# Two-layer graph attention on one core: layer-1 value products of a step split around the second head's scores

## The chip, the core and the metric

The program runs on one core of one Trainium2 chip. The metric is the device time of one execution in microseconds, as the median of several runs. The engines are TensorE (PE in the profile; its weight loads stand apart as PEld), VectorE (DVE), ScalarE (ACT), GpSimd (POOL) and SyncE (SP), which here only issues transfers. Each takes its own instructions in the order in which they are written, and semaphores order them among each other.

## What is computed

A residual network of two layers on 4096 nodes with 512 features. Layer 0 is additive graph attention with 8 heads; layer 1, which the change touches, is masked dot-product attention with 8 heads of 64:

```python
h = jnp.maximum(_layernorm(x, axis=-1), 0.0)
keys    = jnp.einsum('nj,hjk->hnk', h, Wks)
queries = jnp.einsum('nj,hjk->hnk', h, Wqs)
values  = jnp.einsum('nj,hjk->hnk', h, Wvs)
atts = jnp.einsum('hqk,hmk->hqm', queries, keys) / key_dim ** 0.5
atts = atts - 1e+16 * (1.0 - adj)[None, :, :]
atts = jax.nn.softmax(atts, axis=-1)
x = x + jnp.einsum('hqm,hmk,hko->qo', atts, values, Wo)
```

## The kernel before

The program runs layer 0 first (two functions), then the projections of layer 1, then `layer1_attention`, which is all that the change touches. In it the 4096 query rows are cut into 8 blocks of 512 (`nb`). In a block the 8 heads go as 4 pairs (`hp`), and in a pair the 4096 keys go in 32 steps of 128 (`mb`). So there are 8 x 4 x 32 = 1024 steps, and each handles two tiles of 128 keys x 512 queries, one for each head of the pair (`x` = 0, 1). Tiles are counted by `t`: tile 2 x step + x.

What one step does for a tile:

- **Scores** (`scores`, TensorE): a matmul of 512 columns for the main part (L1575), one for a rest and a row of maxima (L1576), and one that adds the mask (L1578), into one of three PSUM banks `sc`. Of every four tiles one, the second head's of an odd `mb`, has its mask added by VectorE instead (L1517), and then lacks L1578. A tile's scores wait until ScalarE has done with the tile three before it, which used the same bank.
- **Exponentials** (ScalarE): twice from the same bank, once in fp32 (`PF`, L1369, ring of 4) and once rounded to fp16 (`PH`, L1373, ring of 8). The second signals `s_P`.
- **Low half** (GpSimd, L1328): `PL` = `PF` - `PH`, so that high and low half together carry the fp32 value.
- **Products** (`products`, TensorE): for both tiles of the step that lies `LAG` = 2 steps back, 16 matmuls with the high half `PH` (L1596 with 65 columns, L1598 with 64) and 8 with the low half `PL` (L1606, 65 columns), all into the two PSUM banks `acc`, one per head. At their end `s_used` is raised.

Beside this each step of `mb` = 2 to 28 does two or three **guards** (64 in a pair) for the next pair: a matmul of 512 columns into one of two banks `gd` (L1559), of which VectorE takes the masked row maximum (L1430). A guard's matmul waits for VectorE's work on the guard two before it (`s_gm`). Steps 4, 7, 10, 12, 15, 18, 20, 23, 26 and 28 have three, the others two. On TensorE the first guard of a step stands behind the first head's scores, the second behind the second head's scores, the third behind the products. On VectorE the order is: first guard, the mask of the second head's tile if the step is odd, the other guards. Steps 29, 30, 31, 0 and 1 have none.

Between two pairs the banks `acc` must be emptied. The last products of a pair are done in step 1 of the next pair. At step 2 ScalarE copies `acc[0]` (L1351), behind the exponentials of step 1's tiles and ahead of those of step 2, and VectorE copies `acc[1]` (L1448). The products of step 2 are the first into the emptied banks, and wait for both copies (`s_ac`, `s_acv`). VectorE divides by the sums at step 3 (L1454, L1456), TensorE turns the result (L1615, step 5), VectorE splits it at step 7 (L1462, L1464), and in the first pair of the next block TensorE multiplies with `Wo` (L1622). In the third and fourth pair VectorE also makes the next block's mask, in 32 pieces (L1414).

The order of all this is written out by hand in `body` of each engine. The statement of the order on TensorE before the change is `scores(.., 0)`, first guard, `scores(.., 1)`, second guard, `products`, third guard, rest.

Of the kernel before, what the change touches and what calls it, by code (L numbers as in the profile page):

```python
# [1050 lines left out]
def layer1_attention(nc, T, DR):  # L1051
# [66 lines left out]
    with ExitStack() as ctx:  # L1118
# [422 lines left out]
        def _(pe):  # L1541
# [7 lines left out]
            def guard(it, nxt, gi, count, blk):  # L1549
                par = nxt % 2  # L1550
                s, x, c = gi // (2 * MC), gi // MC % 2, gi % MC
                if gi == 0:
                    pe.wait_ge(s_Q[nxt], blk * 96 + 96)
                if s == 0 and x == 0 and c % (MC // GROUPS) == 0:
                    pe.wait_ge(s_KA[par][c // (MC // GROUPS)], count * 64 + 64)
                if gi >= 2 or not isinstance(it, int):

                    pe.wait_ge(s_gm, it * GUARDS + (gi - 1))
                nc.tensor.matmul(gd[gi % 2][:, :], QA[:, nxt, x, s * P:(s + 1) * P], KA[:, par, x, c * QB:(c + 1) * QB],  # L1559
                                 start=True, stop=True).then_inc(s_G, 1)  # L1560
# [17 lines left out]
                    mm = nc.tensor.matmul(bank, idm[:, :], MT[:, mb, :], start=False, stop=True)  # L1578
                mm.then_inc(s_S, 1)

            def products(nb, step):
                hp, mb = divmod(step, NT)
                if mb == 0:

                    pe.wait_ge(s_ac, nb * HP + (hp + 1))
                    pe.wait_ge(s_acv, nb * HP + (hp + 1))
                if mb % PER == 0:
                    pe.wait_ge(s_V[mb // PER], nb * (16 * HP) + 16 * (hp + 1))

                pe.wait_ge(s_P, nb * TILES + (CREDIT + 2 * step + 2))  # L1590
                first, last = mb == 0, mb == NT - 1
                for x in range(2):
                    t = 2 * step + x
                    for s in range(SUB):
                        rows = PH[:, t % H_RING, s * P:(s + 1) * P]
                        nc.tensor.matmul(acc[x][:, s * K:(s + 1) * K], rows, V[:, mb, x, 0:K],  # L1596
                                         start=first and s == 0, stop=False, skip_group_check=True)
                        nc.tensor.matmul(acc[x][:, s * K:s * K + D], rows, V[:, mb, x, VL:VK],  # L1598
                                         start=False, stop=False, skip_group_check=True)

                for x in range(2):
                    t = 2 * step + x
                    own = by_pool(t)
                    pe.wait_ge(s_lowp if own else s_low, nb * SPLITS[own] + (PER_RING[own] + split_count(t)))
                    for s in range(SUB):
                        mm = nc.tensor.matmul(acc[x][:, s * K:(s + 1) * K], PL[:, t % H_RING, s * P:(s + 1) * P], V[:, mb, x, 0:K],  # L1606
                                              start=False, stop=last, skip_group_check=True)
                mm.then_inc(s_used, 1)
# [30 lines left out]
            def body(nb, first):  # L1639
                for hp in range(HP):  # L1640
                    for mb in range(NT):
# [15 lines left out]
                        scores(nb, hp, mb, 0)  # L1657
                        for gi in guards[:1]:
                            guard(it, nxt, gi, count, blk)
                        scores(nb, hp, mb, 1)  # L1660
                        for gi in guards[1:2]:
                            guard(it, nxt, gi, count, blk)
# [1 line left out]
                            crow(it)  # L1664

                        if step >= LAG:
                            products(nb, step - LAG)
                        elif not first:
                            products(nb - 1, step - LAG + STEPS)
                        for gi in guards[2:]:  # L1670
                            guard(it, nxt, gi, count, blk)
                        if hp:
# [4 lines left out]
            for nb in range(NB):  # L1677
                body(nb, nb == 0)
            for step in range(STEPS - LAG, STEPS):
                products(NB - 1, step)  # L1680
            for mb in range(NT):
                finish(NB - 1, HP - 1, mb)

# [54 lines left out]
```

## Time and profile before

| | us |
|---|---|
| median of 3 runs | 4757.16 (4754.87 to 4759.1) |
| the profiled execution's own time | 4749.95 |
| its span, from the first to the last instruction | 4748.2 |

The 1024 steps of layer 1 run from 2107 to 4742 us of the span. A row of a timeline has the start, the duration, the engine, the line, the operation and the tile written and those read; behind a bracket stands the idle time ahead of it and what ended it. Durations of matmuls are modelled and overlap, so TensorE's real pace is the distance between two starts, and its waits are the distances that are longer than the same pair's elsewhere. In this trace about a third of the records of L1578 are missing among the matmuls (the weight loads of the same line are all there), which leaves holes of one matmul in a timeline.

### The profile page before, as it was taken

The numbers are of one execution on the slowest core, as the hardware profiler recorded it, in microseconds if no ns is written. First come the engines' busy times: TensorE is split into PE (matmuls) and PEld (weight loads), VectorE is DVE, ScalarE is ACT, GpSimd is POOL, SyncE is SP. The second block draws the span as 40 slices with busy tenths as digits, with TensorE's granted clock in tenths as the row PEclk, the third lists the DMA queues.
The fourth block names the chain that finished last, engine by engine and source line by source line (L and its number), as shares of the span: only waits on it lengthen the run. The fifth ranks groups of instructions, "written<-read, shape, count | busy, mean of one in ns | idle before, by whom it ended". The sixth has DMA issues, their size and how long they took to land. (4 is left out here: it accounts for less than half of the span.)

```text
span 4748.2 us, 116365 instructions
## 1 busy us (share of the span) xinstructions
PE 4406.2 (93%) x42765; PEld 2133.6 (45%) x43276; DVE 3713.2 (78%) x7749; ACT 3083.7 (65%) x5769; POOL 3452.3 (73%) x2969
## 2 busy tenths in 40 slices
PE   6699999999999969859999999999999999999998
PEld 3222222222222224416556556555565565565554
DVE  4399999998999833377877968878878778688787
ACT  3355555555555523328878778778878787788785
POOL 2376676676677610029989889889989898899896
PEclk9899999999999979969999999999999999999999
DMA  3254454455453223362433533433434335334334
GB/s 136 67 163 136 130 158 143 136 149 155 136 144 114 73 99 114 105 202 82 143 102 104 152 107 98 146 94 113 143 90 130 114 98 157 101 95 151 98 110 127
DMA packets 424960, 583.35 MB, mean 123 GB/s; under 512 B 45584, under 2 KB 234384, under 8 KB 419408
## 3 DMA queue, kind: packets, MB, share of 16 engines
q1 hardware_dynamic: 419152, 559.08, 38.9%
q0 software_dynamic: 5120, 16.78, 1.2%
q8 instruction: 339, 5.55, 0.5%
q14 instruction: 221, 1.81, 0.1%
q10 hardware_dynamic: 128, 0.13, 0.0%
HBM read 499.02 MB, written 76.82 MB: 121 GB/s over the span
## 5 line engine op out<-in xcount | busy, mean ns | idle before, releaser
L1328 POOL TENSOR_TENSOR d_PL<-d_PF,d_PH 128x512 f16<-128x512 f32 x2048 | 2353.2, 1185 | 424.2 <-ACT d_PH L1373 420.3
L1430 DVE CUSTOM_DVE_ANT_0 d_junk<-d_gd,d_MR 128x512 bf16<-128x512 f32 x2112 | 1428.9, 686 | 380.7 <-issue 352.8
L1369 ACT ACTIVATE d_PF<-d_sc 128x512 f32<-128x512 f32 x2048 | 1279.7, 625 | 581.3 <-DVE d_sc L1517 378.4
L1373 ACT ACTIVATE d_PH<-d_sc 128x512 f16<-128x512 f32 x2048 | 1289.4, 630 | 0.0
L747 DVE SCALAR_TENSOR_TENSOR b_P<-b_R,u,b_A 128x512 f32<-128x512 f32 x1792 | 1195.6, 739 | 91.7 <-ACT b_A L650 48.9
L791 PE MATMUL b_acc<-b_P,V 128*64 128x512 f32 x4096 | 950.4, 601 | 47.8 <-DVE b_P L747 29.3
L1559 PE MATMUL d_gd<-d_KA,d_QA 128*128 128x512 f16 x2112 | 816.9, 387 | 129.0 <-DVE d_gm L1430 77.9
L1575 PE MATMUL d_sc<-d_QA,d_KA 128*128 128x512 f16 x2048 | 777.4, 380 | 20.1 <-ACT d_PH L1373 15.9
L1576 PE MATMUL d_sc<-d_QL,d_KB 128*128 128x512 f16 x2048 | 776.6, 379 | 0.0
L1596 PE MATMUL d_acc<-d_V,d_PH 128*128 128x65 f16 x8192 | 638.8, 192 | 3.5 <-ACT d_oC L1351 1.3
L1598 PE MATMUL d_acc<-d_V,d_PH 128*128 128x64 f16 x8192 | 639.9, 193 | 0.0
L1596 PEld LDWEIGHTS d_acc<-d_V,d_PH 128*128 128x128 f16 x8192 | 576.6, 98 | 125.7 <-ACT d_oC L1351 18.6
L615 POOL TENSOR_TENSOR b_P<-b_G,b_AS 128x512 f32<-128x512 f32 x256 | 328.1, 1282 | 383.2 <-PE b_den L798 306.9
L791 PEld LDWEIGHTS b_acc<-b_P,V 128*64 128x64 f32 x4096 | 288.5, 137 | 681.1 <-issue 356.0
L1598 PEld LDWEIGHTS d_acc<-d_V,d_PH 128*128 128x128 f16 x8192 | 539.9, 97 | 112.3
L650 ACT ACTIVATE b_A<-b_stage 128x512 f32<-128x512 f32 x256 | 153.9, 601 | 653.1 <-DVE b_P L747 569.3
L798 PE MATMUL b_den<-b_P,V 128*2 128x512 f32 x4096 | 485.9, 592 | 0.0
L1517 DVE SCALAR_TENSOR_TENSOR d_sc<-d_MT,d_sc 128x512 f32<-128x512 bf16 x512 | 353.2, 690 | 110.1 <-PE d_sc L1576 109.9
L1606 PE MATMUL d_acc<-d_V,d_PL 128*128 128x65 f16 x8192 | 413.8, 193 | 1.4 <-POOL d_PL L1328 1.4
L1578 PE MATMUL d_sc<-d_MT,d_idm 128*128 128x512 bf16 x1025 | 389.0, 379 | 0.0
L1559 PEld LDWEIGHTS d_gd<-d_KA,d_QA 128*128 128x128 f16 x2112 | 205.7, 97 | 393.9 <-DVE d_gm L1430 165.1
L597 POOL TENSOR_TENSOR b_D<-b_stage,b_rm 128x512 f32<-128x512 f32 x256 | 329.4, 1287 | 23.0 <-DMA b_stage<-in_adjT 13.5
(132 smaller groups left out, 4225.7 us busy)
## 6 DMA issues: line engine op xcount, KB each, us to landing
d_stage<-in_adj SPq DMA_DIRECT2D x288, 256.0 KB, 3.4
d_V<-scratch_v SPq DMA_DIRECT2D x131, 520.0 KB, 4.4
b_stage<-in_adjT SPq DMA_DIRECT2D x128, 512.0 KB, 4.9
b_rows<-in_adj SPq DMA_DIRECT2D x112, 512.0 KB, 3.7
d_MT<-scratch_mt SPq DMA_DIRECT2D x35, 1024.0 KB, 6.4
d_KA<-scratch_kh SPq DMA_DIRECT2D x272, 128.0 KB, 2.9
d_KA<-scratch_kl SPq DMA_DIRECT2D x272, 128.0 KB, 3.2
d_KB<-scratch_kh SPq DMA_DIRECT2D x264, 128.0 KB, 3.2
```

The source lines that it names most:

```text
L747: nc.vector.scalar_tensor_tensor(out=PT[:, m % P_STEPS, h, :], in0=R[:, par, h, :], scalar=T["u"][:, m, h:h + 1], in1=A[m % A_RING][:, :], ...
L791: nc.tensor.matmul(acc[h // 2][x * D:(x + 1) * D, :], T["V"][:, m, h, 0:D], PT[:, m % P_STEPS, h, :], start=(m == 0), stop=(m == NT - 1))
L798: mm = nc.tensor.matmul(den[i * DEN:i * DEN + 2, :], T["V"][:, m, h, D:D + 2], PT[:, m % P_STEPS, h, :], start=(m == 0 and x == 0), stop=( ...
L1328: eng.tensor_tensor(PL[:, t % H_RING, :], PF[:, t % F_RING, :], PH[:, t % H_RING, :], ALU.subtract).then_inc(s_lowp if by_pool(t) else s_l ...
L1369: nc.scalar.activation(PF[:, t % F_RING, :], sc[(nb * TILES + t) % BANKS][:, :], ACT.Exp, scale=EXP_SCALE)
L1373: nc.scalar.activation(PH[:, t % H_RING, :], sc[(nb * TILES + t) % BANKS][:, :], ACT.Exp, scale=EXP_SCALE).then_inc(s_P, 1)
L1430: nc.vector.tensor_tensor_reduce(out=junk[:, gi % 2, :], in0=gd[gi % 2][:, :], in1=MR[:, s, c * QB:(c + 1) * QB], scale=1.0, scalar=-3.0e3 ...
L1559: nc.tensor.matmul(gd[gi % 2][:, :], QA[:, nxt, x, s * P:(s + 1) * P], KA[:, par, x, c * QB:(c + 1) * QB], start=True, stop=True).then_inc ...
L1575: nc.tensor.matmul(bank, KA[:, par, x, mb * P:(mb + 1) * P], QA[:, hp, x, :], start=True, stop=False)
L1576: mm = nc.tensor.matmul(bank, KB[:, x, mb * P:(mb + 1) * P], QL[:, hp, x, :], start=False, stop=not own)
L1596: nc.tensor.matmul(acc[x][:, s * K:(s + 1) * K], rows, V[:, mb, x, 0:K], start=first and s == 0, stop=False, skip_group_check=True)
L1598: nc.tensor.matmul(acc[x][:, s * K:s * K + D], rows, V[:, mb, x, VL:VK], start=False, stop=False, skip_group_check=True)
```

## The change

`products` becomes two functions. `products_high` has the waits for the two `acc` copies, for the values `V` and for the exponentials, and the 16 matmuls of the high halves. `products_low` has the wait for GpSimd's low halves, the 8 matmuls of these and the signal `s_used`. On TensorE `products_high` now stands ahead of the second head's scores of the step, behind the first guard. `products_low` stays where `products` was. Nothing is added or taken away, and no other engine's order changes.

```diff
-            def products(nb, step):
+            def products_high(nb, step):
                 hp, mb = divmod(step, NT)
                 if mb == 0:
                     pe.wait_ge(s_ac, nb * HP + (hp + 1))
                     pe.wait_ge(s_acv, nb * HP + (hp + 1))
...
+            def products_low(nb, step):
+                mb = step % NT
+                last = mb == NT - 1
                 for x in range(2):
...
                         scores(nb, hp, mb, 0)
                         for gi in guards[:1]:
                             guard(it, nxt, gi, count, blk)
+                        if step >= LAG:
+                            products_high(nb, step - LAG)
+                        elif not first:
+                            products_high(nb - 1, step - LAG + STEPS)
                         scores(nb, hp, mb, 1)
                         for gi in guards[1:2]:
                             guard(it, nxt, gi, count, blk)
...
                         if step >= LAG:
-                            products(nb, step - LAG)
+                            products_low(nb, step - LAG)
```

TensorE, step 2 of the second pair of the first block, before. `d_acc_copied` is the wait for ScalarE's copy of the accumulators:

```order
L1575 MATMUL d_sc<-d_QA,d_KA 128x512 [waits d_exp_done]
...
L1559 MATMUL d_gd<-d_KA,d_QA 128x512 [waits d_ka_in00,d_q_in2]
L1575 MATMUL d_sc<-d_QA,d_KA 128x512 [waits d_exp_done]
...
L1559 MATMUL d_gd<-d_KA,d_QA 128x512
L1596 MATMUL d_acc<-d_V,d_PH 128x65 [waits d_v_in0,d_exp_done,d_acc_copied_by_vector,d_acc_copied]
...
L1606 MATMUL d_acc<-d_V,d_PL 128x65 [waits d_low_by_gpsimd]
```

The same place after:

```order
L1575 MATMUL d_sc<-d_QA,d_KA 128x512 [waits d_exp_done]
...
L1559 MATMUL d_gd<-d_KA,d_QA 128x512 [waits d_ka_in00,d_q_in2]
L1596 MATMUL d_acc<-d_V,d_PH 128x65 [waits d_v_in0,d_exp_done,d_acc_copied_by_vector,d_acc_copied]
...
L1575 MATMUL d_sc<-d_QA,d_KA 128x512 [waits d_exp_done]
...
L1559 MATMUL d_gd<-d_KA,d_QA 128x512
L1609 MATMUL d_acc<-d_V,d_PL 128x65 [waits d_low_by_gpsimd]
```

The matmul that waits for the copies has moved ahead of the second head's three score matmuls and of the second guard.

TensorE, step 7 of the same pair, which has three guards, before:

```order
L1559 MATMUL d_gd<-d_KA,d_QA 128x512 [waits d_guard_max]
L1575 MATMUL d_sc<-d_QA,d_KA 128x512 [waits d_exp_done]
L1576 MATMUL d_sc<-d_QL,d_KB 128x512
L1559 MATMUL d_gd<-d_KA,d_QA 128x512 [waits d_guard_max]
L1596 MATMUL d_acc<-d_V,d_PH 128x65 [waits d_exp_done]
...
L1606 MATMUL d_acc<-d_V,d_PL 128x65 x3
L1559 MATMUL d_gd<-d_KA,d_QA 128x512 [waits d_guard_max]
```

And after:

```order
L1559 MATMUL d_gd<-d_KA,d_QA 128x512 [waits d_guard_max]
L1596 MATMUL d_acc<-d_V,d_PH 128x65 [waits d_exp_done]
...
L1575 MATMUL d_sc<-d_QA,d_KA 128x512 [waits d_exp_done]
L1576 MATMUL d_sc<-d_QL,d_KB 128x512
L1559 MATMUL d_gd<-d_KA,d_QA 128x512 [waits d_guard_max]
...
L1609 MATMUL d_acc<-d_V,d_PL 128x65 x3
L1559 MATMUL d_gd<-d_KA,d_QA 128x512 [waits d_guard_max]
```

The first and the third guard keep their place in the step; the second, and the second head's scores ahead of it, now stand behind the 16 matmuls of the high halves.

## Rows read from the trace of the kernel before

**Rows 1.** The page: busy time of the engines, share of the span, instructions.

```profile
PE 4406.2 (93%) x42765; PEld 2133.6 (45%) x43276; DVE 3713.2 (78%) x7749; ACT 3083.7 (65%) x5769; POOL 3452.3 (73%) x2969
```

**Rows 2.** Layer 1's steps as one stretch: length, then each engine's busy time.

```profile
2107.00:4742.00 2635.00, 2526.76 (x32385) 1540.56 (x32896) 2086.57 (x5232) 2100.05 (x4128) 2353.17 (x2048) 1.00 0.40 117
```

**Rows 3.** Groups of instructions in that stretch: count, busy, mean ns, idle before.

```profile
L1328 POOL TENSOR_TENSOR d_PL<-d_PF,d_PH 128x512 f16<-128x512 f32 x2048 | 2353.2, 1185 | 424.2 <-ACT d_PH L1373 420.3
...
L1559 PE MATMUL d_gd<-d_KA,d_QA 128*128 128x512 f16 x2048 | 778.5, 380 | 79.3 <-DVE d_gm L1430 54.4
...
L1578 PEld LDWEIGHTS d_sc<-d_MT,d_idm 128*128 128x128 bf16 x1536 | 149.8, 98 | 182.5 <-issue 0.8
```

**Rows 4.** Waits in that stretch: us in total, times, longest.

```profile
PEld d_gd L1559 <- DVE d_gm L1430: 123.6, 220, 2.3
...
PEld d_sc L1575 <- ACT d_PH L1373: 54.8, 133, 1.1
...
PEld d_acc L1596 <- ACT d_oC L1351: 18.6, 31, 0.7
```

**Rows 5.** TensorE in step 2 of a second pair, from step 1's last scores.

```profile
3497.20 0.38 PE L1576 MATMUL d_sc<-d_QL,d_KB 128*128 128x512 f16 x1
...
3498.15 0.38 PE L1575 MATMUL d_sc<-d_QA,d_KA 128*128 128x512 f16 x1
...
3499.01 0.38 PE L1575 MATMUL d_sc<-d_QA,d_KA 128*128 128x512 f16 x1
...
3499.66 0.38 PE L1559 MATMUL d_gd<-d_KA,d_QA 128*128 128x512 f16 x1
3500.12 0.20 PE L1596 MATMUL d_acc<-d_V,d_PH 128*128 128x65 f16 x1
...
3500.63 0.40 PE L1606 MATMUL d_acc<-d_V,d_PL 128*128 128x65 f16 x8
```

**Rows 6.** ScalarE at the same place: step 1's second tile, and the copy.

```profile
3498.52 0.78 ACT L1369 ACTIVATE d_PF<-d_sc 128x512 f32<-128x512 f32 x1
...
3499.48 0.59 ACT L1351 ACTIVATE d_oC<-d_acc 128x260 f32<-128x260 f32 x1
```

**Rows 7.** VectorE there: step 1's mask, step 2's second guard, the division, step 3.

```profile
3497.62 0.69 DVE L1517 SCALAR_TENSOR_TENSOR d_sc<-d_MT,d_sc 128x512 f32<-128x512 bf16 x1 [3.29 <-PE d_sc L1576]
...
3500.23 0.69 DVE L1430 CUSTOM_DVE_ANT_0 d_junk<-d_gd,d_MR 128x512 bf16<-128x512 f32 x1 [0.16 <-PE d_gd L1559]
...
3500.84 0.20 DVE L1454 RECIPROCAL d_rd<-d_oC 128x8 f32<-128x8 f32 x1
...
3502.59 0.68 DVE L1430 CUSTOM_DVE_ANT_0 d_junk<-d_gd,d_MR 128x512 bf16<-128x512 f32 x1
```

**Rows 8.** TensorE's guards: step 4's first, step 6's second, step 8's first.

```profile
3503.76 0.38 PE L1559 MATMUL d_gd<-d_KA,d_QA 128*128 128x512 f16 x1
...
3510.01 0.38 PE L1559 MATMUL d_gd<-d_KA,d_QA 128*128 128x512 f16 x1
...
3514.46 0.39 PE L1559 MATMUL d_gd<-d_KA,d_QA 128*128 128x512 f16 x1 [0.39 <-DVE d_gm L1430]
```

**Rows 9.** VectorE in steps 6 and 7: second guard, the split, step 7's first guard.

```profile
3510.56 0.69 DVE L1430 CUSTOM_DVE_ANT_0 d_junk<-d_gd,d_MR 128x512 bf16<-128x512 f32 x1 [0.16 <-issue]
...
3511.18 0.69 DVE L1462 TENSOR_SCALAR d_oN<-d_misc 128x512 f16<-128x512 f32 x1
...
3512.51 0.68 DVE L1430 CUSTOM_DVE_ANT_0 d_junk<-d_gd,d_MR 128x512 bf16<-128x512 f32 x1
```

**Rows 10.** TensorE: step 23's second head's scores; step 24's first guard.

```profile
3551.43 0.38 PE L1576 MATMUL d_sc<-d_QL,d_KB 128*128 128x512 f16 x1
...
3553.53 0.39 PE L1559 MATMUL d_gd<-d_KA,d_QA 128*128 128x512 f16 x1
```

**Rows 11.** VectorE in step 23: the mask, and the second guard.

```profile
3552.17 0.69 DVE L1517 SCALAR_TENSOR_TENSOR d_sc<-d_MT,d_sc 128x512 f32<-128x512 bf16 x1
3552.77 0.68 DVE L1430 CUSTOM_DVE_ANT_0 d_junk<-d_gd,d_MR 128x512 bf16<-128x512 f32 x1
```

More of the change, by code:

```diff
@@ L1590, in products @@
                 pe.wait_ge(s_P, nb * TILES + (CREDIT + 2 * step + 2))
-                first, last = mb == 0, mb == NT - 1
+                first = mb == 0
                 for x in range(2):
@@ L1666, in body @@
                         if step >= LAG:
-                            products(nb, step - LAG)
+                            products_low(nb, step - LAG)
                         elif not first:
-                            products(nb - 1, step - LAG + STEPS)
+                            products_low(nb - 1, step - LAG + STEPS)
                         for gi in guards[2:]:
@@ L1679, in _ @@
             for step in range(STEPS - LAG, STEPS):
-                products(NB - 1, step)
+                products_high(NB - 1, step)
+                products_low(NB - 1, step)
             for mb in range(NT):
```

## The prediction, written before the changed kernel had run

> **What bounds the kernel now.** Read the page first: PE is busy for 93% of the span [rows 1]. As matmuls overlap, that says little, so I take the stretch of layer 1's steps by itself and count. TensorE's clock is at its upper level (2.4 GHz, a granted share of 1.00) in all of it [rows 2]. Two neighbouring matmuls of 512 columns start about 0.216 us apart: the guard at 3499.66 comes three of them after 3499.01 [rows 5]. The 16 products of the high half take 3500.12 to 3500.63, 0.51 us or 0.03 us each [rows 5]; I use 0.5. The stretch has 2048 guards, 2048 tiles with two score matmuls each and 1536 masks added by TensorE [rows 3], with 384 matmuls for `Wo` (12 for each of 4 row groups in 8 blocks): 8064 x 0.216 = 1742. Three groups of 8192 products (16 + 8 in each of 1024 steps) at 0.03 give 737. With some 20 us for transposes and the rows of maxima that is 2499 us of 2635. So TensorE is occupied for 95% of the stretch and waits for about 140 us. Nothing the change does makes that work less; all it can do is move waits, and 140 us is the most that it can win.
>
> The other engines: GpSimd is busy for 2353 us of the 2635, 89%, ScalarE and VectorE for 2100 and 2087 [rows 2]. None is the bound of the whole stretch, but each works in chains. The third view is who TensorE waits for: guards for VectorE (124 us summed at the weight loads, 220 times), scores for ScalarE (55 us, 133 times), and the first products of a pair for ScalarE's copy, 31 times, 18.6 us [rows 4]. These waits stand at fixed steps of each pair, so I follow the change through such steps, and for each ask: does the moved wait end later than TensorE now arrives, and does what is now behind it start a chain on VectorE?
>
> **What the change removes and adds.** Nothing: the same matmuls, the same waits. Three things move.
>
> *The exponentials' wait* of the high halves asks for the two tiles of two steps back. The first head's scores, just ahead of it, already ask for the second of these tiles (three tiles back). It is free, as before. `V` and GpSimd's low halves are waited for at times that hardly change.
>
> *The wait for the copies, step 2 of each pair but the very first (31 times).* ScalarE runs without a pause from before this place; its copy starts at 3499.48, and the high halves start at 3500.12 [rows 5, 6]. Before the change the second head's scores (3499.01) and second guard (3499.66) filled the time, so TensorE waited only from 3499.88 to 3500.12, 0.24 us. Now it arrives at 3499.01 and waits until 3500.12: 1.11 us, or 0.87 more. Queued behind the wait are the second head's scores and the second guard, which then run after it; nothing later makes up for them where TensorE is the bound. To this comes what ScalarE itself is late: the mask of step 1's second tile started at 3497.62, 0.42 after the start of its last score matmul (3497.20) [rows 5, 7], and will start 0.5 later; its exponentials started at 3498.52, 0.9 behind the mask, of which some 0.7 is the mask's own time [rows 6, 7]. So 0.5 - 0.2 = 0.3 is late, less what TensorE gains at step 0, where the second head's scores wait for ScalarE today and no longer will. I take 0.2, between 0 and 0.3. Sum: 0.87 + 0.2 = **1.07 us**.
>
> *Second guards 0.5 us later in the step.* A late guard costs nothing by itself. It costs where VectorE had been waiting for it and then has a chain of work whose end TensorE awaits.
>
> - Step 2 to 4. The second guard goes from 3499.66 to 3500.32 + 0.5 + 0.65 = 3501.47, 1.81 later. VectorE had taken it up at 3500.23, without a queue (it had waited 0.16), then does the division, and reaches step 3's first guard at 3502.59 [rows 7]: now 3504.40, done at 3505.01. TensorE's first guard of step 4 needs that; it stood at 3503.76 [rows 8] and by the term above would stand at 3504.83. With 0.14 for the signal (below) it can start at 3505.15: **0.32 us** more in the first three pairs. In the fourth pair VectorE also has pieces of the mask to make and no slack up to step 10, so I let the whole 1.81 through there, in place of 1.07 + 0.32.
> - Step 6 to 8. VectorE takes step 6's second guard at 3510.56 after a wait, splits the turned result (3511.18), and reaches step 7's first guard at 3512.51 [rows 9]. TensorE's guard of step 8 waits for step 7's second one, and already lost 0.39 at 3514.46 [rows 8]. Step 6's second guard (3510.01) moves by 0.5, the chain with it, and so does step 8's start: **0.5 us**, in all pairs, partly as a wait of step 7's third guard.
> - Odd steps with three guards. In step 23 VectorE's mask starts at 3552.17, when VectorE is free; the scores would have let it start at 3551.43 + 0.42 = 3551.85 [rows 10, 11]. Moved by 0.5 that is 3552.35, 0.18 later. Its second guard (3552.77) ends at 3553.38, and TensorE's next first guard starts at 3553.53, 0.15 behind it, so it waits there already and takes the shift in full [rows 10, 11]. The same at step 15, other than in the third pair, where mask pieces are in the way: 56 places x **0.18 us**. In even steps with three guards the slack just vanishes; I put them at nothing, and at 0.1 each (7 in a pair, some 200 places, 20 us) at worst.
>
> Sum: 23 x (1.07 + 0.32 + 0.5) = 43.5; fourth pairs 8 x (1.81 + 0.5) = 18.5; 56 x 0.18 = 10. Together **72 us**. On the profiled execution's 4749.95 that is 4822; the median of the runs stands 7 us above it, so I say **4829**.
>
> *A rule against this.* The weight loads of this stretch are busy for 1541 us of 2635, 58% [rows 2]. The Trainium skill, page "Perfetto Trace Analysis", section "Identifying the Most-Contended Engine", says to judge TensorE's headroom by the share of LDWEIGHTS and not by busy matmuls. By that rule TensorE would have 42% to spare and GpSimd at 89% would be the fullest engine; the waits added would disappear in the spare time. The count of starts above speaks against it.
>
> **The rivals.**
>
> 1. *TensorE isn't the bound of its steps* (GpSimd is, at 89%): the added 72 us are absorbed, 4757. For it: GpSimd's share. Against: over the stretch it waits 420 us for ScalarE [rows 3], and TensorE's starts leave only 5% open. That the moved instructions don't move is excluded by their order. 4%.
> 2. *Only the copies' wait costs.* VectorE has 548 us idle in the stretch (2635 - 2087) and makes up for late guards. Then 31 x 0.87 to 1.07 = 27 to 33 us: 4784 to 4790. It decides at step 4 and step 8: the first guard's wait there stays at 0 and 0.39. 17%.
> 3. *Faster: even spacing pays.* The scores of a step's two tiles come closer to evenly, and the guards of a two-guard step start 1.2 to 1.4 us apart and 1.1 from the next, in place of 0.65 to 0.87 and 1.6 (own 0.216 each, scores 0.43 or 0.65, products 0.75). The waits of scores for ScalarE (55 us at the loads) and guards for VectorE (124) fall by half, about 90 less at the loads, of which much is hidden under running matmuls; as 50 us won and the copies' 20 paid, 4727. It needs VectorE's chains to be limited by when TensorE supplies guards, not by their own length; rows 9 show a chain without gaps. 8%.
> 4. *Much slower: ScalarE and GpSimd run dry.* Every second head's tile that VectorE masks (512 of them) is later by up to 0.5. If ScalarE's ring of three banks had no slack, each would cost TensorE 0.2 to 0.5: 100 to 250 us, 4860 to 5010. Against: in guard steps the mask waits for VectorE, not for the scores, and moves by 0.18 only [rows 10, 11]. 9%.
>
> **How the numbers follow.** Forecast 62%, with its own range of 4810 (step 6 to 8 and the odd steps at half, ScalarE at 0) to 4849 (the even steps at 0.1). Rival 2 has 17%. A range from 4780 to 4850 holds both and a little of rival 4: 8 in 10. A measurement of this kernel can tell about 0.2% (10 us) from no change. Faster than that: 8%. Within it: 5% (rival 1, and a half-absorbed remainder). Slower: 87%.
>
> **What would show it.** In the changed kernel's waits, the products' weight load (L1596) waits for ScalarE's copy 31 times with some 1.1 to 1.3 us each, in all 33 to 40 us, where it was 18.6 (rival 2 sees this alone). In step 4 of the first three pairs the first guard waits 0.3 us; at steps 7 and 8 third and first guard wait 0.8 to 0.9 together; at steps 16 and 24 the first guard waits about 0.2. Waits of scores for ScalarE at steps 0 and 1 go, and win nothing, as the copy's time is ScalarE's. Busy times of all engines are unchanged. If the waits for VectorE (L1559 for `d_gm`) don't grow, the second part of the sum was wrong; if the copies' wait is not near 1.1, the first.

## The result: 1.25% slower, and where the time went

| us | before | after |
|---|---|---|
| median of 4 runs each | 4756.01 (4753.17 to 4759.1) | 4814.53 (4812.84 to 4816.89) |
| ratio, with its 95% interval | | 1.0125 (1.0109 to 1.0141) |
| the profiled execution's own time | 4749.95 | 4812.84 |
| its span | 4748.2 | 4811.1 |
| layer 1's steps: first score of step 0 to TensorE's last instruction | 2634.1 | 2700.3 |

The changed kernel takes 58.5 us more by the medians. The profiled executions are 62.9 apart: 66.2 in layer 1's steps, less 3.3 by which these steps begin earlier in that execution of the changed kernel. (Over all traces of this study they begin anywhere from 2104 to 2113 us, whatever the kernel.) So the whole loss lies in the stretch that the change touches.

The page's line of busy times after the change, beside [rows 1]:

```profile
PE 4402.6 (92%) x42765; PEld 2134.1 (44%) x43276; DVE 3697.0 (77%) x7749; ACT 3100.7 (64%) x5769; POOL 3451.6 (72%) x2969
```

Layer 1's steps as one stretch, columns as in [rows 2]:

```profile
2104.00:4805.00 2701.00, 2526.37 (x32385) 1540.72 (x32896) 2071.26 (x5232) 2117.07 (x4128) 2352.28 (x2048) 1.00 0.39 114
```

The counts are those of before. All five busy times of the stretch are within 1% of before, and the clock is granted in full. Only the length differs. TensorE has no more work than before, so the 66 us are waits.

The waits in that stretch, beside [rows 4]: us in total, times, longest.

```profile
PEld d_gd L1559 <- DVE d_gm L1430: 187.5, 385, 2.4
...
PE d_gd L1559 <- DVE d_gm L1430: 97.4, 188, 2.1
...
PEld d_acc L1596 <- ACT d_oC L1351: 52.5, 31, 1.7
PE d_acc L1596 <- ACT d_oC L1351: 37.3, 31, 1.2
```

Both families that the prediction named have grown: guards that wait for VectorE from 123.6 to 187.5 us at the weight loads, in 385 places for 220, and the products that wait for ScalarE's copy from 18.6 to 52.5 us in the same 31 places.

These rows hold idle time of the weight loads, part of which a running matmul covers. To add waits up I use starts: the distance between two neighbouring TensorE starts, less what the same two instructions show where nothing waits (0.216 us for 512 columns, 0.03 for a product). Summed over the 8 blocks that gives 141.5 us before and 207.2 after, by pair:

| waits of TensorE, us, sum over 8 blocks | pair 1 | pair 2 | pair 3 | pair 4 |
|---|---|---|---|---|
| before | 20.9 | 17.0 | 45.9 | 57.7 |
| after | 34.0 | 31.9 | 61.7 | 79.6 |

The difference is 65.7, which is the 66.2 of the stretch. A pair gains 1.6 to 2.0 us of waits, a fourth pair 2.7. The same difference by step, over all 8 blocks:

| where | us more |
|---|---|
| step 2, all pairs | 35.1 |
| step 7, all pairs | 13.7 |
| steps 15 and 16 | 5.0 |
| steps 23 and 24 | 6.6 |
| step 4 of the fourth pairs | 6.9 |
| step 12 of the fourth pairs | 3.7 |
| steps 10 and 20 of the fourth pairs | -3.7 |
| step 31 | -3.2 |
| all others, step 4 of the first three pairs among them | 1.6 |

**Followed through one pair.** The pair is the one of [rows 5 to 11]. TensorE after the change, from the first score of step 2:

```profile
3529.33 0.39 PE L1575 MATMUL d_sc<-d_QA,d_KA 128*128 128x512 f16 x1
...
3529.98 0.38 PE L1559 MATMUL d_gd<-d_KA,d_QA 128*128 128x512 f16 x1
...
3531.57 0.20 PE L1596 MATMUL d_acc<-d_V,d_PH 128*128 128x65 f16 x1 [1.20 <-ACT d_oC L1351]
...
3532.07 0.38 PE L1575 MATMUL d_sc<-d_QA,d_KA 128*128 128x512 f16 x1
...
3532.72 0.38 PE L1559 MATMUL d_gd<-d_KA,d_QA 128*128 128x512 f16 x1
...
3536.06 0.38 PE L1559 MATMUL d_gd<-d_KA,d_QA 128*128 128x512 f16 x1
...
3542.81 0.38 PE L1559 MATMUL d_gd<-d_KA,d_QA 128*128 128x512 f16 x1
...
3546.05 0.39 PE L1559 MATMUL d_gd<-d_KA,d_QA 128*128 128x512 f16 x1 [0.39 <-DVE d_gm L1430]
...
3547.26 0.39 PE L1559 MATMUL d_gd<-d_KA,d_QA 128*128 128x512 f16 x1 [0.39 <-DVE d_gm L1430]
...
3586.67 0.39 PE L1559 MATMUL d_gd<-d_KA,d_QA 128*128 128x512 f16 x1 [0.29 <-DVE d_gm L1430]
```

The first high-half product could start at 3529.98 + 0.216 = 3530.20 and starts at 3531.57: a wait of 1.37, where it was 0.25. The second head's scores (3532.07) and the second guard (3532.72) stand behind it. Then the same instructions are subtracted, before from after:

| instruction | before | after | difference | added since |
|---|---|---|---|---|
| step 2, first score | 3498.15 | 3529.33 | 31.18 | |
| step 4, first guard | 3503.76 | 3536.06 | 32.30 | 1.12 |
| step 8, first guard | 3514.46 | 3547.26 | 32.80 | 0.50 |
| step 24, first guard | 3553.53 | 3586.67 | 33.14 | 0.34 |

The 1.12 is the whole of step 2's wait, so step 4 adds nothing. The 0.50 comes in at step 7's third guard (3546.05). The 0.34 is 0.17 each for the odd three-guard steps 15 and 23. That is 1.96 in this pair. In the changed kernel these waits are the same to 0.02 us in every block and in the first three pairs (save the very first pair, step 16 of the third, which waited before too, and one step 24).

VectorE in the same pair: step 1's mask, step 2's second guard, the division, step 3's first guard; then step 6's second guard and step 7's first, as in [rows 7] and [rows 9]. The division of before, beside which the new one is read, comes first:

```profile
3501.08 1.59 DVE L1456 TENSOR_TENSOR d_oR<-d_oC,d_rd 128x512 f32<-128x512 f32 x1
```

```profile
3529.29 0.70 DVE L1517 SCALAR_TENSOR_TENSOR d_sc<-d_MT,d_sc 128x512 f32<-128x512 bf16 x1 [3.27 <-PE d_sc L1576]
...
3533.29 0.69 DVE L1430 CUSTOM_DVE_ANT_0 d_junk<-d_gd,d_MR 128x512 bf16<-128x512 f32 x1 [2.04 <-PE d_gd L1559]
...
3534.14 1.09 DVE L1456 TENSOR_TENSOR d_oR<-d_oC,d_rd 128x512 f32<-128x512 f32 x1
3535.15 0.68 DVE L1430 CUSTOM_DVE_ANT_0 d_junk<-d_gd,d_MR 128x512 bf16<-128x512 f32 x1
...
3543.36 0.69 DVE L1430 CUSTOM_DVE_ANT_0 d_junk<-d_gd,d_MR 128x512 bf16<-128x512 f32 x1 [0.66 <-issue]
...
3545.31 0.68 DVE L1430 CUSTOM_DVE_ANT_0 d_junk<-d_gd,d_MR 128x512 bf16<-128x512 f32 x1
```

The second guard is taken up 3533.29 - 3500.23 - 31.18 = 1.88 later than before, near the 1.81 forecast. But step 3's first guard is only 3535.15 - 3502.59 - 31.18 = 1.38 later. The 0.50 in between is the division: 1.09 us here, 1.59 before. Why the same instruction on the same data is faster is the first surprise of this case; it is taken up with the division in halves, below.

### The profile page after: what moved, and what is told of

Read it like the earlier page. It is cut to its first block and busy times, and to the rows that moved or that the text cites. A ratio compares the mean times of both kernels' runs of the same rounds, so it can differ in the third digit from the quotient of the medians.

```text
span 4811.1 us, 116365 instructions
## 1 busy us (share of the span) xinstructions
PE 4402.6 (92%) x42765; PEld 2134.1 (44%) x43276; DVE 3697.0 (77%) x7749; ACT 3100.7 (64%) x5769; POOL 3451.6 (72%) x2969
## 3 DMA queue, kind: packets, MB, share of 16 engines
q14 instruction: 221, 1.81, 0.1%
## 5 line engine op out<-in xcount | busy, mean ns | idle before, releaser
L1369 ACT ACTIVATE d_PF<-d_sc 128x512 f32<-128x512 f32 x2048 | 1263.3, 617 | 631.0 <-DVE d_sc L1517 455.6
L1373 ACT ACTIVATE d_PH<-d_sc 128x512 f16<-128x512 f32 x2048 | 1270.4, 620 | 0.0
L1596 PE MATMUL d_acc<-d_V,d_PH 128*128 128x65 f16 x8192 | 638.5, 192 | 40.8 <-ACT d_oC L1351 37.3
L1596 PEld LDWEIGHTS d_acc<-d_V,d_PH 128*128 128x128 f16 x8192 | 578.3, 98 | 131.7 <-ACT d_oC L1351 52.5
L1609 PEld LDWEIGHTS d_acc<-d_V,d_PL 128*128 128x128 f16 x8192 | 382.7, 97 | 238.1 <-POOL d_PL L1328 1.8
```

The source lines that it names most:

```text
L1369: nc.scalar.activation(PF[:, t % F_RING, :], sc[(nb * TILES + t) % BANKS][:, :], ACT.Exp, scale=EXP_SCALE)
L1373: nc.scalar.activation(PH[:, t % H_RING, :], sc[(nb * TILES + t) % BANKS][:, :], ACT.Exp, scale=EXP_SCALE).then_inc(s_P, 1)
```

## The experiments

The theory: three separate places carry the loss. In step 2 the high halves arrive early at a copy that is not ready; at steps 6 to 8, and at steps 15/16 and 23/24, scores or guards that come 0.5 late start a VectorE chain whose end TensorE awaits. The rival: only the copies' wait costs. Each edit below is against the changed kernel unless it says before. The runs came in three groups; the kernel before had a median of 4760.24 us beside the first (step 2 alone old, step 2 alone new, guard ahead, copy early), 4755.72 beside the second (four steps late, division in halves, split in step 6, copy early in before), and 4755.76 beside the third (both, and split in step 6 in the changed kernel).

### Step 2 alone as before

```diff
-                        if step >= LAG:
+                        if step >= LAG and not (mb == LAG):
                             products_high(nb, step - LAG)
...
+                        if step >= LAG and (mb == LAG):
+                            products_high(nb, step - LAG)
...
                         if step >= LAG:
                             products_low(nb, step - LAG)
```

The case of the first two steps of a block is edited alike.

> The changed kernel, with the high halves of step 2 of each pair (the first into the emptied accumulators) back at the step's end, and all other steps as changed. Theory A (fixed places: the copies' wait, then late second guards): the 31 waits for the copies fall from 1.37 us back to about 0.25, and the fourth pair's step 4 loses the 1.1 us that it gained: 4814.5 - 35 - 9 = about 4771, between 4765 and 4780. What stays are the waits of steps 7 and 8 (0.89 together) and 16 and 24 (0.24). Theory B (only the copies' wait costs): 4756. Theory C (the later second tile slows ScalarE and GpSimd in every step, and TensorE with them): above 4800.

Measured: 4790.42 us, 1.0066 (1.0049 to 1.0083). Waits of layer 1's steps, at the weight loads:

```profile
PEld d_gd L1559 <- DVE d_gm L1430: 191.9, 388, 2.3
...
PEld d_acc L1596 <- ACT d_oC L1351: 22.2, 31, 0.7
```

The copies' wait is back near its old size, and the guards' wait is as large as in the changed kernel. The rival is out: with only the copies' wait to blame this kernel would stand at 4760. But the gain is smaller than the theory's, which said 4765 to 4780. By starts there are 178.5 us of waits, 28.7 less than in the changed kernel. Two things stay. Step 2 still waits 0.39, not 0.25, since steps 0 and 1 keep the new order and ScalarE is still late. And the fourth pairs keep nearly all that they had lost: their steps 4 and 7 together wait 20.7 us over the 8 blocks, where the changed kernel has 21.4 and the kernel before 12.2.

### Step 2 alone in the new order

The opposite edit, on the kernel before: the high halves go ahead of the second head's scores where `mb == LAG`, and stay at the end of every other step.

> The kernel before, with the high halves moved ahead of the second head's scores in step 2 of each pair alone. Theory A: 4756 + 31 x 1.12 + 8 x 1.1 (fourth pair's step 4) = about 4799, between 4790 and 4803; steps 7, 8, 16 and 24 wait as before the change (0.1, 0.34, 0.07, 0.07). Theory B: 4814, all of the loss. Theory C: little over 4765.

Measured: 4798.28 us, 1.0083 (1.0066 to 1.01), inside what was expected, in part by luck: see below.

```profile
PEld d_gd L1559 <- DVE d_gm L1430: 134.0, 221, 2.3
...
PEld d_acc L1596 <- ACT d_oC L1351: 45.3, 31, 1.5
```

Guards wait in 221 places, as before the change (220). Step 2 waits 1.12 (before 0.25): 0.87 more, the prediction's first part of that term to the hundredth. It lacks the 0.25 that ScalarE is late when steps 0 and 1 have the new order too. The expectation had added the whole 1.12 at 31 places, 8 us more than 0.87 gives. Waits that it did not name make up for that: step 4's second guard now waits 0.18 in the first three pairs (0 before), and steps 20 and 21 of the fourth pairs wait about 6 us more over the 8 blocks. In these traces the stretch is 46.4 us longer than before here and 37.4 in the kernel above. Together they make 83.8, more than the 66.2 of both: a loss in the fourth pairs is counted in both, 13.7 of the 17.6 too many. There VectorE has pieces of the mask to make, and either delay ahead of step 4 costs.

### The second guard ahead of the second head's scores

```diff
-                        scores(nb, hp, mb, 1)
                         for gi in guards[1:2]:
                             guard(it, nxt, gi, count, blk)
+                        scores(nb, hp, mb, 1)
```

> The changed kernel, with the second guard ahead of the second head's scores (first scores, first guard, high halves, second guard, second scores, low halves, third guard), so that it starts within 0.15 us of where it stood before the change, while the scores stay late. Theory A (the late second guard starts VectorE's chain late): step 7's new wait of 0.55 goes, 31 x 0.55 = 17 us; steps 16 and 24 keep their 0.24, since there the late scores hold up VectorE's mask; about 4796, between 4788 and 4804. Rival (the late scores are what costs at step 7 too): no change, 4814. Theory C: no change.

Measured: 4832.24 us, 1.015 (1.0133 to 1.0168). Not 4796 but slower than the change itself: the expectation had the wrong sign. TensorE's first guard of step 24 in this kernel, and VectorE's mask and second guard of step 23:

```profile
3596.33 0.38 PE L1576 MATMUL d_sc<-d_QL,d_KB 128*128 128x512 f16 x1
...
3598.10 0.39 PE L1559 MATMUL d_gd<-d_KA,d_QA 128*128 128x512 f16 x1 [0.29 <-DVE d_gm L1430]
```

```profile
3596.74 0.70 DVE L1517 SCALAR_TENSOR_TENSOR d_sc<-d_MT,d_sc 128x512 f32<-128x512 bf16 x1 [0.30 <-PE d_sc L1576]
3597.35 0.68 DVE L1430 CUSTOM_DVE_ANT_0 d_junk<-d_gd,d_MR 128x512 bf16<-128x512 f32 x1
```

Half of the expectation held: with an earlier second guard step 7's 0.55 went to nothing. But now the scores are 0.216 later, VectorE's mask waits for them (it stood idle for 0.30), and on VectorE the mask stands ahead of the second guard, so the earlier guard is of no use. By starts step 24's first guard waits 0.45 (0.24 in the changed kernel, 0.07 before), and step 8's and step 16's the same. A second head's score that is 0.5 late had added 0.17 there; 0.216 more adds 0.21. So in odd three-guard steps it is the second head's score that counts, and past its slack every tenth of a microsecond that it is late costs a tenth. But this alone doesn't make the kernel slower: in the first three pairs what step 7 gains and what steps 8, 16 and 24 lose, some 12 us each over the 8 blocks, cancel. The loss against the changed kernel is in the fourth pairs, which have 96.5 us of waits in place of 79.6; about 9 us of it are at step 1, where the first head's scores wait for 1.50 in place of 0.38, and 6 at step 20. What sets these was not isolated, so the wrong sign is located but not explained.

### ScalarE's copy one tile earlier

In ScalarE's `body`, the copy stands between step 1's two tiles, in place of behind both:

```diff
-                        if mb == COPY_STEP:
-                            if hp:
-                                copy_acc(nb, hp - 1)
...
                         for x in range(2):
+                            if mb == COPY_STEP - 1 and x == 1:
+                                if hp:
+                                    copy_acc(nb, hp - 1)
...
```

> The changed kernel, with ScalarE's copy of the first accumulator one tile earlier in its queue: ahead of the exponentials of step 1's second tile, not behind them. That copy would then end about 1 us earlier. Theory A (TensorE waits for the place of the copy in ScalarE's queue): the wait of step 2 falls from 1.37 to between 0.1 and 0.4, 31 x 1.0 to 1.2 = 31 to 37, and the fourth pair's step 4 gains up to 1.1 more: about 4772, between 4765 and 4785. Rival (TensorE is held there by VectorE's copy, by the values or by exponentials that come at the same time): no change, above 4805.

Measured: 4788.71 us, 1.0059 (1.0042 to 1.0077).

```profile
PEld d_acc L1596 <- ACT d_oC L1351: 23.2, 31, 0.9
...
PE d_acc L1596 <- ACT d_oC L1351: 8.2, 31, 0.4
```

The order of the change stands in every step, and step 2 waits 0.39 (0.55 in fourth pairs) instead of 1.37: it is the copy's time that makes this wait, and ScalarE can give it earlier. As with step 2 alone as before, the gain stops short of the expectation (4765 to 4785), at nearly the same time, and in the same place: in fourth pairs the first guard of step 4 still waits 0.93, its third 0.6, and step 7's third 1.01, together 20.3 us over the 8 blocks.

### Four of the 32 steps as before

```diff
-                        if step >= LAG:
+                        if step >= LAG and not (mb in (2, 6, 15, 23)):
                             products_high(nb, step - LAG)
...
+                        if step >= LAG and (mb in (2, 6, 15, 23)):
+                            products_high(nb, step - LAG)
```

> The changed kernel, with the high halves back at the step's end in steps 2, 6, 15 and 23 of each pair, and ahead of the second scores in the other 28. If the whole loss sits in these four places (Theory A): the copies' wait falls to 0.39 as in the run that undid step 2 alone (0.14 above the kernel before, 31 x 0.14 = 4 us), the new waits of step 7 (0.55), 16 and 24 (0.17 more each) go, and the fourth pair keeps some of its loss, up to 1 us in each of 8: 4760 to 4768 on the scale of 4757 before and 4814.5 changed. If it is spread over the steps (Theory C): 28/32 of the loss stays beside the copies' part, above 4785.

Measured over 10 runs: 4758.4 us, 1.0004 (0.9994 to 1.0014).

```profile
PEld d_gd L1559 <- DVE d_gm L1430: 165.4, 377, 2.3
...
PEld d_acc L1596 <- ACT d_oC L1351: 22.1, 31, 0.7
```

28 of a pair's 32 steps have the new order, and the loss can't be told from nothing; the time is even a little under the 4760 to 4768 of Theory A. Waits by starts are 150.1 us, 8.6 above before, more than the medians are apart (2.7), as the profiled execution of before (4749.95) is among the shortest of its kernel. Steps 7, 16 and 24 no longer have their new waits. So the loss was made in four steps, those that the theory names. In the other 28 the split brings nothing that these runs can tell (0.9994 to 1.0014): where it could save waits, on second guards and second scores, there were some 12 us each at most by starts, and other waits take their place.

### The division in two halves

```diff
-                nc.vector.tensor_tensor(oR[:, :, :].rearrange("p s (x d) -> p x s d", x=2), oC[:, :, :, 0:D],
-                                        rd[:, :, :, :].to_broadcast([P, 2, SUB, D]), ALU.mult).then_inc(s_oN, 1)
+                for x in range(2):
+                    half = nc.vector.tensor_tensor(oR[:, :, x * D:(x + 1) * D], oC[:, x, :, 0:D],
+                                                   rd[:, x, :, :].to_broadcast([P, SUB, D]), ALU.mult)
+                half.then_inc(s_oN, 1)
```

The place is [rows 7] and its neighbour on GpSimd. Before the change the division starts at 3501.08 (above), while a GpSimd instruction runs; the next two rows are that one and the one behind it:

```profile
3500.95 1.17 POOL L1328 TENSOR_TENSOR d_PL<-d_PF,d_PH 128x512 f16<-128x512 f32 x1
```

```profile
3502.06 1.62 POOL L1328 TENSOR_TENSOR d_PL<-d_PF,d_PH 128x512 f16<-128x512 f32 x1
```

And after the change, where the division runs from 3534.14 to 3535.23 (above):

```profile
3533.50 1.18 POOL L1328 TENSOR_TENSOR d_PL<-d_PF,d_PH 128x512 f16<-128x512 f32 x1
```

```profile
3534.63 1.62 POOL L1328 TENSOR_TENSOR d_PL<-d_PF,d_PH 128x512 f16<-128x512 f32 x1
```

GpSimd's instruction ends at 3502.12 before, and the division at 3501.08 + 1.59 = 3502.67: 0.55 later. After, 3534.68 and 3535.23: again 0.55. This holds for 31 of the 32 divisions of either trace, whose durations are 1.09, 1.42 or 1.59 just as GpSimd's instruction has 0.5, 0.9 or 1.0 left; the last, with GpSimd idle, takes 0.69. GpSimd's next instruction then takes 1.62 where the usual one takes 1.17. It looks as if one of the two holds something that the other needs, for a whole instruction at a time. If so, halves must wait twice.

> The changed kernel, with VectorE's division by the sums (L1456, step 3) cut into two instructions of half the size. In six traces that instruction ends 0.55 us after the GpSimd instruction that runs at its start, whenever that is, and alone takes 0.69. If each such instruction has to wait for the running GpSimd instruction to end, and GpSimd then for it (Theory L), the second half waits for one more GpSimd instruction: the two take 1.09 - 0.25 + 1.16 + 0.3 or so, about 2.2 to 2.4 us together, and VectorE's lateness of 1.2 passes on to step 4's first guard, which waits 0.6 to 1.0 us in the first three pairs (0 in the changed kernel): 4814.5 + 15 to 30 = 4830 to 4845. If the length of 1.09 to 1.59 is only a slower pace beside GpSimd, two halves take 1.2 to 1.4 and the time stays at 4814 to 4820.

Measured: 4846.42 us, 1.0192 (1.0172 to 1.0212), 1.4 us above the range given for the lock and far from the 4820 of a slower pace. The two halves take 2.11 together, a little under the 2.2 to 2.4 expected. The division's group and the same place in the timeline of VectorE, GpSimd and TensorE (in this kernel the guard's matmul is line 1561):

```profile
L1457 DVE TENSOR_TENSOR d_oR<-d_oC,d_rd 128x256 f32<-128x256 f32 x64 | 68.8, 1114 | 1.3 <-DVE d_rd L1454 0.2
```

```profile
3550.32 2.11 DVE L1457 TENSOR_TENSOR d_oR<-d_oC,d_rd 128x256 f32<-128x256 f32 x2
3552.36 0.68 DVE L1430 CUSTOM_DVE_ANT_0 d_junk<-d_gd,d_MR 128x512 bf16<-128x512 f32 x1
```

```profile
3549.69 1.17 POOL L1328 TENSOR_TENSOR d_PL<-d_PF,d_PH 128x512 f16<-128x512 f32 x1
```

```profile
3550.81 1.34 POOL L1328 TENSOR_TENSOR d_PL<-d_PF,d_PH 128x512 f16<-128x512 f32 x1
```

```profile
3553.19 0.38 PE L1561 MATMUL d_gd<-d_KA,d_QA 128*128 128x512 f16 x1 [1.00 <-DVE d_gm L1430]
```

GpSimd's instructions end at 3550.86 and 3552.15. The halves end at 3551.14 and 3552.43, each 0.28 behind one, half of the whole division's 0.55. Half the data costs as much waiting as all of it, so VectorE reaches step 3's guard at 3552.36, and TensorE's first guard of step 4, which waits for nothing in the changed kernel, now waits 0.94 by starts (1.00 idle) in the first three pairs. The division's length thus decides whether step 4 waits.

The expectation says of six traces that the division ends 0.55 us after the GpSimd instruction running at its start, "whenever that is". That isn't so in one of them. In the kernel with step 2 alone as before, 23 of the 32 divisions start when GpSimd's instruction has less than 0.1 us left; they take 1.73 and end 1.66 behind it, which is 0.55 behind the *next* GpSimd instruction. The kernel with four steps as before has the same in 23 places. So the 0.55 stands behind a GpSimd instruction each time, but a division that starts right at such an end waits for one more.

### The split one step earlier

`BACK_STEP` is the step in which VectorE splits the turned result (L1462, L1464), by which it comes late to step 7's guards. One digit, in the kernel before, and then the same in the changed kernel:

```diff
-    COPY_STEP, NORM_STEP, TURN_STEP, BACK_STEP, WO_STEP, STORE_STEP = LAG, 3, 5, 7, 11, 28
+    COPY_STEP, NORM_STEP, TURN_STEP, BACK_STEP, WO_STEP, STORE_STEP = LAG, 3, 5, 6, 11, 28
```

> The kernel before, with VectorE's split of the turned result (L1462, L1464) in step 6 in place of step 7. Step 7 has three guards and a mask, step 6 two guards and no mask. Theory A: step 8's first guard no longer waits 0.34, 31 x 0.34 = 10 us, and the fourth pair's waits at steps 7 and 8 shrink, 0 to 5 us: 4757 - 10 to 15 = 4742 to 4747. Rival (VectorE's work is the same, so the wait only moves to another step): 4757.

> The changed kernel, with VectorE's split of the turned result in step 6 in place of step 7. If step 7's and 8's waits (0.55 and 0.34 in the first three pairs) come from the chain that starts with step 6's late second guard and runs through the split (Theory A), both go: 23 x 0.89 = 20 us in the first three pairs, and 0 to 8 in the fourth, where pieces of the mask are in the way: 4814.5 - 20 to 28 = 4787 to 4795. If they come from the late guards and scores of step 7 itself: 4806 or more.

Measured, on the kernel before: 4747.02 us over 10 runs, 0.9983 (0.997 to 0.9995), at the upper end of what was expected; step 8's wait of 0.34 falls to 0.07 in the first three pairs. The gain is small beside the spread of the runs, and the profiled execution (4750.70, above this kernel's median) doesn't show it whole: by starts its waits are only 1.5 us below before, as step 4 of the second pairs and step 20 of the fourth wait some 4 us more each over the 8 blocks. On the changed kernel: 4798.76 us, 1.0096 (1.008 to 1.0111), less gain than expected. Its guard waits, and the two TensorE guards of steps 7 (third) and 8 (first), neither with an idle time of note ahead:

```profile
PEld d_gd L1559 <- DVE d_gm L1430: 173.0, 371, 2.4
```

```profile
3536.01 0.38 PE L1559 MATMUL d_gd<-d_KA,d_QA 128*128 128x512 f16 x1
...
3537.11 0.39 PE L1559 MATMUL d_gd<-d_KA,d_QA 128*128 128x512 f16 x1
```

Step 7's 0.55 is gone, so that wait was the split's chain. Step 8's 0.34 fell only to 0.24. That is the value of steps 16 and 24 in the changed kernel, as 0.07 is theirs in the kernel before. So with the split out of the way step 7 looks like an odd three-guard step such as 15 and 23, where the late second score sets the wait. The edit takes back 15.8 us of the 58.5 (4814.53 to 4798.76, from different groups of runs, whose kernels before differ by 0.25).

### The kernel before with an earlier copy, and with both

> The kernel before, with ScalarE's copy one tile earlier in its queue (ahead of the exponentials of step 1's second tile). TensorE's wait of 0.25 to 0.32 at the first products of a pair, 31 times, should go: 8 us, 4749. It can't win more, since the high halves then stand right behind the second guard. If ScalarE's delay of that tile by 0.3 us shows up in step 3 or 4 instead: 4757.

Measured over 10 runs: 4752.92 us, 0.9991 (0.9981 to 1.0001), which can't be told from before. Step 2's wait of 0.25 is gone, as expected, but now step 4's second guard waits 0.18, and the fourth pairs come out 8 us worse: moved, not saved.

> The kernel before, with ScalarE's copy one tile earlier and VectorE's split in step 6: a version meant to beat both. Apart they measured 2.8 and 8.7 us under the kernel before. They act at different steps (2 and 8), so the sum is 10 to 13 us: 4743 to 4746 on the scale of 4756.

Measured over 9 runs: 4744.67 us, 0.9975 (0.9965 to 0.9985). The two edits together on the kernel before make the fastest kernel of this study, 11 us below before and inside the expected 4743 to 4746. Its interval overlaps that of the split alone, so that the earlier copy adds something isn't shown.

```profile
PEld d_gd L1559 <- DVE d_gm L1430: 127.0, 237, 2.5
```

The row of L1596 waiting for ScalarE's copy does not occur any more.

## The prediction, point by point

- **TensorE is the bound of its steps.** Right. Its work is unchanged, its waits grew by 65.7 us, and the stretch by 66.2. The first rival, that waits vanish in TensorE's spare time, fell with it. The weight loads are busy for 1540.72 of 2701 us, 57%. The Trainium skill, "Perfetto Trace Analysis", section "Identifying the Most-Contended Engine", judges TensorE by two measures, MFU (the arithmetic done as a share of the peak) and the busy share of LDWEIGHTS; the prediction used the second alone. By it there was room for the added waits. The measurement decides here: there was none.
- **The copies' wait, +1.07.** Measured +1.12. Its parts were right too: 0.87 from the early arrival (0.87 in the kernel with step 2 alone in the new order), and 0.25 for a late ScalarE, where 0.2 was taken. That something is won back at step 0, for which a tenth was taken off, did not hold: the second scores' 0.14 there went, but the first scores now wait 0.13.
- **Step 4 in the first three pairs, +0.32.** Wrong: the measured value is 0. This is the step that failed. The prediction carried the 1.81 delay through VectorE's division unchanged, with the 1.59 us of the trace. That number isn't a constant of the instruction: it came from where in a GpSimd instruction the division starts, and with the new timing it is 1.09. The 0.50 saved is more than the 0.32 that was to be passed on. With the division made longer (2.11 in halves) step 4 waits 0.94. That the *length* decides is therefore shown, and the rest of this step's path was sound: as an estimate from these two, a division of 1.59 would have given 0.94 - (2.11 - 1.59) = 0.42.
- **Steps 6 to 8, +0.5.** Measured +0.50 from start to start, as a wait of 0.55 at step 7's third guard; step 8's first guard kept its 0.34. That the wait runs through VectorE's split was shown by moving it away, and that it starts with the late second guard by the kernel with the guard ahead: the 0.55 went both times.
- **Odd steps with three guards, 56 times 0.18.** Measured 0.17. The guard-ahead run showed that the late second score is the cause, through VectorE's mask. (One reading is off by little: the prediction lets the guard of 3552.77 end at 3553.38, where VectorE's next instruction starts; by its row's 0.68 it ends at 3553.45.)
- **Even steps, nothing.** Right; with steps 2, 6, 15 and 23 as before the kernel stands at 1.0004.
- **Fourth pairs, +2.31 each, and 0.18 for each of two odd steps: 2.67.** Measured +2.7, which is luck in part. By step (sums over 8 blocks, divided by 8): steps 2 and 4 gave 1.20 + 0.86 = 2.06, where 1.81 was said; step 7 gave 0.29 for 0.5; 0.46 at step 12 was not foreseen, and neither were the 0.46 that steps 10 and 20 give back. The division takes 1.42 there in either trace, so that nothing is saved on it.
- **The sum.** 72 us were said for the stretch, 66 came. The missed term is 23 x 0.32 = 7.4 too much, and the copies' wait took 31 x 0.05 = 1.6 more than said; the fourth pairs' total is near what was said. The profiled execution stands at 4812.84 where 4822 was said. The median has 4814.53 where 4829 was said: to the 72 the prediction added the 7 us by which the median lay above the profiled execution before, and after the change the profiled one lies only 1.7 under its median.
- **The other rivals.** "Only the copies' wait costs" fell: with that wait taken back (step 2 alone as before) the kernel still loses 30 us. "Even spacing pays" fell, though half of it is there: by starts second guards went from 11.0 to 0.5 us of waits and second scores from 13.1 to 1.1, but first guards went from 39.3 to 61.4 and third ones from 19.9 to 41.6. "ScalarE and GpSimd run dry" did not happen: that would have cost in every step, and the steps outside the table come to 1.6 us together.

What the prediction didn't see, and the expectations for step 2 as before, the earlier copy and the guard ahead missed again: taking away one cause of delay in a fourth pair doesn't give back that cause's share. It looks as if VectorE's own work sets the time there, with pieces of the mask in its queue, and any of several delays uses up the same slack; no run moved the pieces, so this is argued and not shown. What exactly sets the remaining 0.4 to 1.8 us at the fourth pairs' steps 4 and 7 was not isolated.

## What to carry to other kernels

Splitting a block of work around other work cost nothing here in most steps and a lot in few: look for the steps where the moved part meets a once-per-loop wait, or where what is now behind it starts a chain on another engine that comes back, and leave the old order there (four of 32 steps held the whole loss). Before moving anything, write down for each engine queue what stands *ahead* of the late item: a guard issued earlier on TensorE is worth nothing if VectorE has a mask ahead of it. And the one gain of this case that can be told from nothing, under 0.3%, was not in TensorE's order at all: it came from moving a small piece (the split, with or without the copy) by one step on an engine that TensorE waits for.

## What the runs showed of the hardware

VectorE's division, with two SBUF operands, has no fixed duration beside a busy GpSimd. The 128x512 fp32 instruction took 0.69 us with GpSimd idle, and 1.09, 1.42 or 1.59 with it busy in the traces before and after; each ended 0.55 us (halves: 0.28) after the end of the GpSimd instruction that ran at its start. GpSimd's next instruction took 1.62 instead of 1.17, or 1.34 behind a half. In the kernel with step 2 alone as before and in the one with four steps as before, where GpSimd had less than 0.1 us left when the division started, it took 1.73 and ended 0.55 behind the next GpSimd instruction instead: it seems to have missed the gap.

The pieces of the mask (L1414), which read only one tile in SBUF, vary too. In layer 1's steps before, and then after:

```profile
L1414 DVE TENSOR_SCALAR d_MR<-d_stage,d_brow 128x512 bf16<-128x512 f32 x256 | 199.8, 780 | 15.4 <-DMA d_stage<-in_adj 15.0
```

```profile
L1414 DVE TENSOR_SCALAR d_MR<-d_stage,d_brow 128x512 bf16<-128x512 f32 x256 | 186.6, 729 | 18.2 <-DMA d_stage<-in_adj 17.8
```

One takes 0.47 us at least and up to 1.50 before; most of them end 0.28 us behind a GpSimd instruction, and the others take less than 0.49. So the change, which shifts the engines against each other, also alters the pieces' durations, 13.2 us in all. This is one more way in which it reaches the third and fourth pairs, where the pieces are made; what it is worth at their steps was not followed.

VectorE's guards and masks of scores beside it, which have an operand in PSUM, stayed at 0.68 to 0.70 in the rows above. The Trainium skill, "SBUF — State Buffer", section "Who interferes with whom", says that only the pair of ports that VectorE and GpSimd share causes contention, and that it is an exclusive lock; the traces agree with a lock, as the 0.55 and 0.28 above are counted from a whole instruction's end.

The second point is how regular such a kernel is. Once the stall of step 2 had shifted TensorE against GpSimd, the division fell on another part of GpSimd's instruction, and did so in the same way in all of the first three pairs. A duration read from a trace may thus belong to the phase between two engines, and a change that moves one against the other changes it.
